# Two attention blocks and two feed-forward blocks on eight cores: the second unit's operand rows by matmul, the first unit's row maxima slot by slot in PSUM, new instruction orders on all engines

## The chip, the cores and the metric

One Trainium2 chip; the program runs on 8 cores, each with its own 8 of the 64 batch entries. No core talks to another. The metric is the device time of the slowest core in microseconds. A profile shows one execution on one core; its span runs from the first to the last instruction.

## The reference, cut to what matters

Four blocks with residual sums, all float32. `x` and `ctx` are 64 x 64 x 256.

```python
x = x + L0_xattn(layernorm(x), ctx, ctx)      # 8 heads, softmax over 256 keys, gamma scale
x = x + L0_ffn(layernorm(x))                  # top-4 of 16 experts + 1 shared, swiglu 256 -> 128 -> 256
x = x + L1_xattn(layernorm(x), ctx, ctx)      # projections, 8 heads of 32 columns, W_o
x = x + L1_ffn(layernorm(x))                  # bitlinear 256 -> 704 -> 256, int8-like activations, ternary weights
# L0_xattn, of interest here (8 heads, each 8 rows of the 64):
qk = einsum('bhdq,bhdl->bhql', q, k) / sqrt(8); sm = softmax(qk); out = gamma * einsum('bhql,bhdl->bhdq', sm, v)
```

## The kernel before, in words

**Units.** A core's 8 batch entries are 4 units of 128 rows (2 entries x 64 rows), numbered 0 to 3. Everything is done unit by unit, in steps that are named by unit, stage letter and number: 1H4 is step 4 of stage H of unit 1. Each engine runs its steps in the order that the table `ORDER` (L49) writes out for it, one after the other; semaphores make a step wait for what it needs, and everything behind it on that engine waits with it. So the order alone settles what can overtake what.

**Stages of a unit.** N loads inputs. A is the first layer norm and the splitting of x and ctx in a high and a low part. O (unit 0) or A, P (the others) make the operand rows: for each head its 8 rows, repeated as high, high and low parts (24 partition rows a head, four heads side by side on partitions; the 2 x 8 heads of a unit are four "slots" of four). For unit 0 that is 16 matmuls with the selector `move` (O, L1151) and a copy by ACT and one by DVE; for the others the parts are written to DRAM (`send_rows`, L437) and fetched back rearranged (`fetch_rows`, L449), unit 1's on ACT's queue (L622), the rest on SP's. K transposes ctx into `vpad`. H (L1171) makes scores of a slot in two PSUM buffers, from which DVE takes the negated row maxima (L856, one reduction of 128x1024 a step, 8 steps a unit). M (L1189, L876) splits the maxima in a high and a low part, transposes them, and for units 1 to 3 sends them by DMA into two further rows of the operand (L461). X (L1201) makes the transposed scores with the maxima subtracted: in unit 0 by 16 extra matmuls with `pick` and `mT_0` (L1222), in the others through the two further rows. ACT takes the exponential (L639), V (L1227) multiplies with the values into OD. G and F collect numerator and denominator; F ends the first block (DVE, L886). R is the second norm and the router. E (L1271), T (L1291), Z (L1298), with Y on DVE, are the experts in 9 groups (shared, then 8 pairs); Z adds into one PSUM buffer Y, which J reads after Z8. C is the third block (C0 to C10), D the fourth (D0 to D28). U on ACT and POOL splits the nine groups of expert weights; L loads weights, Q and S quantise the last block's. W (L1125) is a matmul of ones whose result nobody reads.

**Score buffers.** H, M, X, G, R, K, O, S, C and D on PE take PSUM buffers in turn, from a ring of two (S0, S1), and of three (with GU) until 0E0. `score_turn` (L1138) waits until the last user of the buffer is read, as `score_read` (L414) tells.

**What surrounds the change on PE.** Before, the first expert step follows the last maxima of unit 1 and the first scores of unit 2:

```
1H6[..] 0W21 0R1 0R3 1M0 2H0 0E0 0E1 1X0 0T0 0W22 0W23 0S0 0T1 1X2 1V0 0E2 ...
```

On DVE the matching stretch is `1H0 1H1 1H2 1H3 0F0 0Q0 0R0 1H4 1H5 0R1 1H6 1H7 0R2 1M0 0R4 2H0 2H1`; 0R2 is what 0E0 waits for.

Of the kernel before, what the change touches and what calls it, by code (L numbers as in the profile page):

```python
# [32 lines left out]
class Chain:  # L33
# [35 lines left out]
    0A0 0I1 0A1 0A2 0I0 0A3 0I4 0O1 1A0 1A2 0I3 0I5 1A1 0H0 1A3 0H1 2A0 0H2 0H3 0H4 0H5 0H6 0H7 0I2 2A2 0M0 2A1
    3A0 2A3 1H0 1H1 1H2 1H3 0F0 0Q0 0R0 1H4 1H5 0R1 1H6 1H7 0R2 1M0 0R4 2H0 2H1 3A2 0R5 0E0 0R6 0Y0 0E1 0Y1 0S0  # L70
    0Q3 0E2 0Y2 0E3 2H2 2H3 0Y3 2H4 2H5 3A1 0E4 0Y4 2H6 2H7 0E5 3A3 0Y5 2M0 0E6 0Y6 0Q4 0Q5 0E7 0Y7 0E8 0Y8 1F0
    0J0 0C0 1R0 0C1 1R1 0C4 1R2 1R4 3H0 3H1 1E0 0C6 1Y0 1R5 1R6 1E1 1Y1 0C7 1E2 1Y2 2F0 1E3 1Y3 3H2 3H3 0C9 2R0
    1E4 0C10 1Y4 1E5 2R1 3H4 1Y5 3H5 0D0 1E6 0D3 1Y6 3H6 3H7 1E7 0D4 1Y7 0D5 0D9 0D6 2R2 0D7 0D8 3M0 1E8 1Y8 2R4
    0D12 2E0 2Y0 0D10 0D14 0D13 0D15 2R5 2E1 2R6 2Y1 2E2 0D16 2Y2 1J0 0D28 1C0 2E3 2Y3 2E4 2Y4 1C1 1C4 2E5 2Y5
    2E6 2Y6 0D17 1C6 3F0 3R0 3R1 1C7 2E7 2Y7 2E8 2Y8 3R2 1C9 3R4 3R5 3R6 3E0 3E1 3Y0 3Y1 0D18 2J0 0D19 0D20 0D21
    0D26 0D22 0D27 3E2 3Y2 3E3 3Y3 2C0 1C10 2C1 3E4 3Y4 3E5 3Y5 1D0 2C4 3E6 3Y6 0D23 1D3 1D4 2C6 1D9 1D5 1D6 1D7
    1D8 2C7 2C9 3E7 3Y7 1D10 2C10 2D0 2D3 3E8 1D12 3Y8 1D13 2D4 2D5 1D14 1D15 2D6 1D16 2D7 2D9 2D8 1D17 1D28
    2D10 3J0 1D18 3C0 1D19 1D20 2D12 3C1 2D13 1D21 2D16 1D26 1D22 2D14 2D15 3C4 2D17 2D28 0D25 2D18 1D27 2D19
# [387 lines left out]

# [1008 lines left out]
```

## Time and profile before

| | |
|---|---|
| time, median of 3 runs | 225.95 us (225.74 to 226.06) |
| the profiled execution | 224.6 us; span of its slowest core, core 0, 222.6 us |
| spans of the eight cores | 219.6 to 222.6 us |
| busy on core 0 | PE 193.4 us (87%), DVE 164.4 (74%), ACT 111.4 (50%), POOL 38.4 (17%) |
| moved | 16.46 MB in 10139 packets |

The busy time of PE includes the matmuls of ones (W), and a matmul on PE at the lower granted clock (0.50 of 2.4 GHz) lasts longer than at 1.00. The profiled execution takes 2.0 us more than the span of its slowest core.

### The profile page before, as it was taken

What the parts mean: (1) busy time and instruction counts of PE and PEld (TensorE: products, weight loads), DVE (VectorE), ACT (ScalarE), POOL (GpSimd) and SP (SyncE); (2) the same over time, 40 slices, a digit from 0 to 9 for tenths busy, and PEclk for the clock granted to TensorE, in tenths of its full rate; (3) what the DMA queues carried; (4) which work ended last, traced back from release to release, by engine and by line L of the source; (5) the groups of instructions that cost most, each with busy time, mean ns of one, the idle gap of its engine ahead of it and who ended that gap; (6) DMA issues with size and microseconds to landing.
All of it is one profiled execution on the core that took longest, in us unless ns stands there. A gap on an engine that the chain in (4) does not pass through costs nothing.

```text
span 222.6 us, 3967 instructions; the slowest of 8 cores (219.6 to 222.6 us)
## 1 busy us (share of the span) xinstructions
PE 193.4 (87%) x1384; PEld 138.6 (62%) x1384; DVE 164.4 (74%) x450; ACT 111.4 (50%) x232; POOL 38.4 (17%) x43
## 2 busy tenths in 40 slices
PE   1768699966899999979989999999999999977784
PEld 0645574454657765646767777666867777854562
DVE  4896940299884996487899996624788779999873
ACT  3556458731778138666652345845542433533341
POOL 7428744580000000020000100000000010110100
PEclk9965555699679999999999999999999999999999
DMA  6999999568500002250100000001000000000001
GB/s 116 253 286 324 271 245 201 162 141 264 178 27 0 0 0 82 58 133 8 42 0 1 0 9 0 1 3 30 18 3 0 1 0 4 0 0 24 0 27 47
DMA packets 10139, 16.46 MB, mean 74 GB/s; under 512 B 2024, under 2 KB 7560, under 8 KB 9864
## 3 DMA queue, kind: packets, MB, share of 16 engines
q1 hardware_dynamic: 8856, 14.64, 23.8%
q10 hardware_dynamic: 1264, 1.57, 3.1%
q8 instruction: 11, 0.18, 0.4%
q14 instruction: 8, 0.07, 0.1%
HBM read 12.44 MB, written 2.88 MB: 69 GB/s over the span
## 4 chain that ended last, share of the span: by engine, by line
PE 50%; DVE 27%; issue 5%; DMA 5%; SPq 5%; ACT 5%; POOL 1%; ACTq 0%; DVEq 0%
PE GU L1287 15%; DVE mneg L862 9%; PE Y L1307 8%; PE OD L1238 6%; SPq L524 4%; DVE taken L894 3%; PE S L1214 3%; PE GU L1295 2%; DMA proj<-in_w_proj 2%; PE GU L1319 2%; DVE work L955 2%; DMA taken<-od_sb 2%; PE OD L1136 2%; PE S L1391 2%; ACT kmask L725 1%
## 5 line engine op out<-in xcount | busy, mean ns | idle before, releaser
L1287 PE MATMUL GU<-wgu_h,yT_split 128*128 128x512 f32 (+1 forms) x144 | 53.2, 418 | 0.3
L1307 PE MATMUL Y<-wd,work 128*128 128x256 f32 x136 | 35.1, 385 | 0.1
L862 DVE TENSOR_REDUCE mneg<-S 128x4 f32<-128x1024 f32 x27 | 32.1, 1219 | 2.4 <-PE S L1184 2.3
L1287 PEld LDWEIGHTS GU<-wgu_h,yT_split 128*128 128x128 f32 x144 | 27.6, 196 | 9.7 <-issue 2.4
L645 ACT ACTIVATE E<-S 128x1024 f32<-128x1024 f32 x30 | 29.7, 1026 | 7.5 <-PE S L1214 5.3
L1287 PE MATMUL GU<-wgu_l,yT_split 128*128 128x512 f32 (+1 forms) x72 | 28.3, 393 | 0.0
L1307 PEld LDWEIGHTS Y<-wd,work 128*128 128x128 f32 x136 | 23.9, 191 | 4.1 <-issue 0.8
L682 ACT ACTIVATE work<-GU 128x256 f32<-128x256 f32 (+1 forms) x36 | 13.4, 373 | 24.2 <-PE GU L1287 24.2
L939 DVE SCALAR_TENSOR_TENSOR work<-work,GU 128x256 f32<-128x256 f32 (+1 forms) x36 | 14.5, 402 | 12.6 <-ACT work L682 12.5
L691 ACT COPY work<-GU 128x256 f32<-128x256 f32 (+1 forms) x36 | 12.9, 362 | 21.1 <-PE GU L1295 20.7
L569 POOL TENSOR_TENSOR wgu_l<-late,wgu_h 128x1024 fp32r<-128x1024 f32 (+1 forms) x9 | 19.9, 2238 | 10.4 <-ACT wgu_h L605 10.4
L955 DVE SCALAR_TENSOR_TENSOR work<-work,cw,GU 128x128 f32<-128x128 f32 x64 | 19.3, 344 | 0.9
L1238 PE MATMUL OD<-E,vpad 128*32 128x256 f32 x256 | 19.6, 434 | 0.0
L560 POOL TENSOR_TENSOR c_rstd<-c_ve,mhalf 128x1 f32<-128x1 f32 x4 | 2.2, 547 | 78.1 <-DVE c_ve L830 78.1
L1287 PEld LDWEIGHTS GU<-wgu_l,yT_split 128*128 128x128 f32 x72 | 14.2, 198 | 1.7
L1295 PE MATMUL GU<-ident,work 128*128 128x128 f32 x68 | 14.0, 286 | 0.3 <-DVE work L955 0.2
L862 DVE TENSOR_REDUCE mneg<-GU 128x4 f32<-128x1024 f32 x5 | 6.1, 1219 | 10.0 <-PE S L1184 9.9
L1184 PE MATMUL S<-aug 24*128 24x256 f32 x108 | 9.6, 376 | 3.8 <-DVE mneg L862 2.2
L1295 PEld LDWEIGHTS GU<-ident,work 128*128 128x128 f32 x68 | 8.6, 142 | 5.0 <-DVE work L955 1.3
L1238 PEld LDWEIGHTS OD<-E,vpad 128*32 128x32 f32 x256 | 7.3, 119 | 6.7 <-issue 3.3
L1136 PE MATMUL Y<-ones 128*128 128x128 f32 x48 | 10.7, 366 | 0.8 <-DVE ones L780 0.8
L1214 PE MATMUL S<-aug 26*128 26x256 f32 (+1 forms) x120 | 10.4, 372 | 0.7 <-DVE yT_split L881 0.5
(206 smaller groups left out, 327.3 us busy)
## 6 DMA issues: line engine op xcount, KB each, us to landing
late<-in_w_gu SPq DMA_DIRECT2D x8, 512.0 KB, 7.1
wd<-in_w_d SPq DMA_DIRECT2D x1, 2176.0 KB, 12.6
aug<-rows SPq DMA_DIRECT2D x8, 192.0 KB
late<-in_w SPq DMA_DIRECT2D x1, 1408.0 KB, 7.9
rows<-xs SPq DMA_DIRECT2D x4, 256.0 KB, 5.2
aug<-rows ACTq DMA_DIRECT2D x4, 192.0 KB
taken<-od_sb SPq DMA_DIRECT2D x24, 32.0 KB, 1.9
late<-in_w SPq DMA_DIRECT2D x1, 640.0 KB, 7.5
```

Of the source, the lines that this page charges most:

```text
L569: pool.tensor_tensor(wgu_l[:, group(k)], stage_at[k % 4][:, 0:n], wgu_h[:, group(k)].bitcast(F32), ALU.subtract).then_inc(split_l.sem, 1)
L645: act.activation(E[m % 2][:, g0:g0 + 2, :, :].rearrange("p a b c -> p a (b c)"), score_buffer(u, "X", k)[:, :, :], ACT.Exp, scale=float(DH ...
L682: act.activation(th[m % 2][:, 0:gates], GU[m % 2][:, 0:gates], ACT.Tanh, scale=0.5)\
L862: dve.tensor_reduce(dst, score_buffer(u, "H", k)[:, :, :].rearrange("p v (c l) -> p v c l", c=2), AX.X, ALU.max, negate=True).then_inc(s1_ ...
L939: dve.scalar_tensor_tensor(g1[m % 2][:, 0:gates], th[m % 2][:, 0:gates], 1.0, GU[m % 2][:, 0:gates], ALU.add, ALU.mult).then_inc(g1_ready. ...
L955: ins = dve.scalar_tensor_tensor(h[m % 2][:, i * P:(i + 1) * P], g1[m % 2][:, i * P:(i + 1) * P], cw[u % 2][:, e:e + 1], GU[m % 2][:, (2 + ...
L1136: pe.matmul(idle, ones[:, :], ones[:, :], start=True, stop=True)
L1214: ins = pe.matmul(dst[i][:, v, c * L:(c + 1) * L], kaug[u % 2][r, s, c * P:(c + 1) * P], qaug[u % 2][r, s, :], start=True, stop=(u > 0))
L1238: ins = pe.matmul(OD[32 * g:32 * g + 32, half], vpad[u % 2][:, c, at:at + 32], E[m % 2][:, g, c, :], start=(s == 0 and c == 0), stop=(s % ...
L1287: ins = pe.matmul(GU[m % 2][:, 0:width], b[:, c, :], a[:, at:at + width], start=(i == 0), stop=(i == len(parts) - 1))
L1295: ins = pe.transpose(GU[m % 2][:, i * P:(i + 1) * P], h[m % 2][:, i * P:(i + 1) * P], ident[:, :])
L1307: ins = pe.matmul(Y[:, 0:L], hT[m % 3][:, i * P:(i + 1) * P], wd[:, e, :], start=(e == 0), stop=(e == NX - 1))
```

## The change

- Unit 1's operand rows are made like unit 0's: 16 matmuls on PE (1O0, 1O1), one copy by ACT, one by DVE. Its four writes to DRAM, its four fetches on ACT's queue and POOL's fill of `kaug[1]` go.
- Unit 0's row maxima are written into the PSUM buffer that their scores were in, split there slot by slot, transposed by PE in four steps (0M0 to 0M3), and added by DVE into the spare rows of the operand. The 32 matmuls with `pick` go; the X matmuls of unit 0 have 26 rows like the others. A score buffer of unit 0 is held until its slot's maxima are split.
- Two waits are added to the last block (ACT's step 12 and 14, DVE's step 22), and two go from the W steps.
- The orders of all five engines are new. On PE more W steps stand ahead of 0E0 (35 instead of 22), fewer at the end (12 instead of 24).

```diff
-    0N0 0N1 1N1 2N0 0L2 1N0 0L0 0L1 0I1 0L3 2N1 0L9 0L4 3N0 0L6 0L5 0L7 0L8 2A2 2A3 0I0 3N1 2P0 0L10 0L11 1M0
+    0N0 0N1 0L3 0L0 0I1 1N1 0L1 1N0 2N0 0L2 2N1 0L5 0I0 0L4 3N1 3N0 0L6 2A2 0L7 0L8 2A3 2P0 0L10 1M0 0L9 0L11
...
 ACT
+    0A2 0A3 0O0 0U0 1A2 0K0 0U1 0C2 0X0 0X1 1C2 0U2 0U3 1O0 2A2 1A3 0X2 0X3 0U4 0U5 2A3 0U6 0X4 0X5 1K0 0X6 0X7
+    0U7 0G0 0U8 2K0 0R2 0R3 3A2 1X0 1X1 1X2 1X3 0E0 1X4 1X5 0E1 3A3 0T0 0Q0 0T1 0E2 0E3 1X6 0T2 0T3 0Q1 0E4 1X7
...
 DVE
+    0I0 0A0 0I1 0A2 0A1 0A3 0I2 0O1 0I5 0H0 0H1 0I3 0H2 0H3 0M0 1A2 0M1 1A0 0I4 1A1 2A0 0H4 0H5 2A2 1A3 0M2 0H6
+    2A1 0H7 1O1 0M3 2A3 3A0 1H0 1H1 1H2 1H3 0F0 1H4 1H5 1H6 1H7 0R0 2H0 2H1 1M0 0R1 2H2 2H3 0R4 0R2 0R5 3A1 0E0
...
+    1D16 3J0 3C0 1D17 0D26 0D27 2D12 3C1 2D13 2D14 2D15 1D28 2D16 1D18 3C4 2D17 2D28 2D18 1D19 2D19 1D20 2D20
+    1D21 3C6 1D26 1D22 3C7 1D27 3C10 3D0 3D3 3D4 3D5 3D6 3D7 3D8 1D23 3D9 2D21 3D10 2D26 2D22 2D27 3D12 3D13
+    3D14 3D15 3D16 0D25 3D17 3D28 1D25 3D18 3D19 3D20 3D21 3D26 3D22 3D27 2D23 2D25 3D23 3D25
...
 PE
+    0W0 0W1 0W2 0W3 0W4 0W5 0O0 0O1 0H0 0W6 0W7 0W8 0W9 0W10 0K0 0H2 0W11 0C2 0W12 0M0 0M1 0X0 0W13 1C2 0H4 0W14
+    0W15 1O0 0M2 0W16 0X2 0V0 0H6 1O1 0V1 0X4 0W17 0M3 1K0 0X6 0V2 1H0 0V3 1H2 0G0 1H4 0W18 1H6 0W19 0W20 0W21
+    0W22 0W23 0W24 2H0 2K0 0W25 0W26 1M0 0W27 2H2 0W28 0W29 0R1 0R3 0W30 0W31 1X0 0W32 0W33 0W34 1X2 1V0 0E0 1X4
+    0E1 1V1 2H4 0T0 1V2 0E2 2H6 0T1 0Z0 0E3 1X6 0Z1 0T2 2M0 0T3 0E4 0E5 0Z2 0S0 1V3 2X0 0T4 0Z3 0T5 0E6 0E7 2X2
...
+    3Z5 1D14 3Z6 3T8 3Z7 3Z8 2D11 2D12 2D14 3C3 3C4 3C9 3W0 3C6 3W1 3C7 3C8 0D24 3W2 3W3 3W4 3W5 1D24 3W6 3W7
+    3D11 3W8 3W9 3D12 3D14 0D25 1D25 2D24 3W10 3W11 2D25 3D24 3D25
...
-                 "H": lambda: [(s1_read, u, k)], "M": lambda: [(mt_copied, u, 0)], "X": lambda: [(exp_ready, u, k)],
+                 "H": lambda: [(s1_read, u, k) if u or k % 2 else (mhl0_ready, 0, k // 2)], "M": lambda: [(mt_copied, u - 1, 0) if u else (mt0_copied, 0, k)], "X": lambda: [(exp_ready, u, k)],
...
+                kept = score_buffer(u, "H", k - k % 2)[:, 0, 0:8].rearrange("p (g c) -> p g c", c=2)
...
+                    dst = kept[:, g0:g0 + 2, :]
...
+                    chain.done(dve.tensor_copy(high.bitcast(F32R), kept))
+                    dve.tensor_tensor(low.bitcast(F32R), kept, high, ALU.subtract).then_inc(mhl0_ready.sem, 1)
...
+                    dve.wait_ge(mt0_ready.sem, mt0_ready.at(0, k))
+                    dve.tensor_tensor(qaug[0][:, k, :], qaug[0][:, k, :].bitcast(F32),
+                                      score_buffer(0, "M", k)[:, 0, 0:L], ALU.add).then_inc(mt0_copied.sem, 1)
...
-                    if u == 0:
-                        for i in range(2):
-                            for v in range(2):
-                                r = slice(64 * i + 32 * v, 64 * i + 32 * v + 8)
-                                ins = pe.matmul(dst[i][:, v, c * L:(c + 1) * L], pick[r, s, :], mT_0[r, :],
-                                                start=False, stop=True)
```

## Rows read from the trace of the kernel before

**Rows 1.** Span and mean granted clock, two of the eight cores.
```profile
core 0: 222.6 us, clock 0.916
core 1: 220.1 us, clock 0.930
```

**Rows 2.** Line L1287 (experts) on core 0, then core 1: ns min/median/max, start to end.
```profile
L1287 PE MATMUL GU<-wgu_h,yT_split x8: 415/604/629, 58.2 to 61.7; 128*128 128x256 f32 x4, 128*128 128x512 f32 x4
...
L1287 PE MATMUL GU<-wgu_h,yT_split x8: 415/606/628, 55.7 to 59.3; 128*128 128x256 f32 x4, 128*128 128x512 f32 x4
```

**Rows 3.** Busy time by stretch, core 0; granted clock, DMA share and GB/s stand last.
```profile
58.16:63.64 5.48, 5.44 (x27) 4.11 (x24) 5.17 (x17) 3.85 (x7) 0.00 (x0) 0.50 0.23 78
63.64:195.75 132.11, 128.82 (x919) 92.65 (x918) 101.58 (x286) 68.32 (x150) 6.04 (x11) 1.00 0.07 17
195.75:222.60 26.85, 18.66 (x145) 13.10 (x144) 20.08 (x68) 9.26 (x26) 2.44 (x5) 1.00 0.06 20
```

**Rows 4.** The chain that ended last, core 0, 42 to 53 us: start, us, what.
```profile
42.97 4.47 DVE mneg L862 x4
...
47.51 1.76 DVE taken L894
...
51.47 2.26 DVE mneg L862 x2
```

**Rows 5.** Timeline of core 0, 10 to 18 us.
```profile
10.04 1.22 DVE L852 CAST aug<-GU 128x1024 fp32r<-128x1024 f32 x1 [0.51 <-PE GU L1158]
...
13.19 2.05 PE L1319 MATMUL GU<-cx,proj 128*128 128x256 f32 x4 [1.17 <-DMA proj<-in_w_proj]
...
16.19 0.75 ACT L722 COPY v<-GU 64x256 f32<-64x256 f32 x2 [0.41 <-PE GU L1321]
...
17.32 1.11 ACT L725 COPY kmask<-GU 32x256 f32<-32x256 f32 x3
```

**Rows 6.** Timelines, 33 to 39 us: two rows of core 0, one of core 1.
```profile
33.43 1.93 PE L1238 MATMUL OD<-E,vpad 128*32 128x256 f32 x16
...
34.46 1.02 ACT L645 ACTIVATE E<-S 128x1024 f32<-128x1024 f32 x1
...
38.50 1.07 PE L1238 MATMUL OD<-E,vpad 128*32 128x256 f32 x16
```

**Rows 7.** Issues of the maxima's DMA; chain; DMA issues of the page (KB, us to landing).
```profile
L464 SPq DMA_DIRECT2D aug<-mT x6: 526/561/664, 58.0 to 131.5; - x6
...
92.14 1.95 DMA taken<-od_sb
...
wd<-in_w_d SPq DMA_DIRECT2D x1, 2176.0 KB, 12.6
```

**Rows 8.** Timeline of PE, core 0, 63 to 67 and 174 us.
```profile
63.41 0.71 PE L1136 MATMUL Y<-ones 128*128 128x128 f32 x4
...
65.13 0.51 PE L1214 MATMUL S<-aug 26*128 26x256 f32 x8 [0.26 <-ACT E L645]
65.57 1.07 PE L1238 MATMUL OD<-E,vpad 128*32 128x256 f32 x16
...
174.46 0.61 PE L1403 MATMUL S<-ident_bf,late 128*128 128x128 bf16 x6
```

**Rows 9.** Timeline of DVE, core 0, from 3J0 (first row) on; then line L1022.
```profile
195.75 0.41 DVE L962 TENSOR_TENSOR xr<-xr,Y 128x256 f32<-128x256 f32 x1
...
197.84 0.41 DVE L973 TENSOR_SCALAR z<-xr,c_mv,c_rstd 128x256 f32<-128x256 f32 x1
...
202.97 0.47 DVE L1097 SCALAR_TENSOR_TENSOR xr<-S,rs,xr 128x256 f32<-128x256 f32 x1
...
204.03 0.42 DVE L984 COPY late<-S 128x256 f32<-128x256 f32 x1 [0.16 <-PE S L1346]
...
L1022 DVE TENSOR_SCALAR late<-late,rs x8: 377/400/421, 170.8 to 217.4; 128x384 f32<-128x384 f32 x4, 128x320 f32<-128x320 f32 x4
```

More of the change, by code:

```diff
@@ L67 @@
+    3D24
     """,
     "DVE": """
[L69 to L78, printed above, removed]
@@ L441, in send_rows @@
             eng.wait_ge(ready.sem, ready.at(u))
-            eng.dma_start(rows[u - 1, :, :, first:second + 1:second - first, side, :].rearrange("h r c l -> (h r) c l"),
+            eng.dma_start(rows[u - 2, :, :, first:second + 1:second - first, side, :].rearrange("h r c l -> (h r) c l"),
                           xs[:, side, 0, :].bitcast(F32).unsqueeze(1).to_broadcast([P, 2, L]))\
@@ L445, in send_rows @@
             eng.wait_ge(low_ready[side].sem, low_ready[side].at(u))
-            eng.dma_start(rows[u - 1, :, :, PARTS[side][1][0], side, :].rearrange("h r l -> (h r) l"),
+            eng.dma_start(rows[u - 2, :, :, PARTS[side][1][0], side, :].rearrange("h r l -> (h r) l"),
                           xs[:, side, 1, :].bitcast(F32)).then_inc(rows_out[side].sem, 16)
@@ L602, in split_weights @@
                 if k >= NG - 2:
-                    act.wait_ge(rows_ready[0].sem, 1)
-                    act.wait_ge(rows_ready[1].sem, 1)
+                    for side in range(2):
+                        act.wait_ge(rows_ready[side].sem, rows_ready[side].at(1))
                 act.copy(wgu_h[:, group(k)], stage_at[k % 4][:, 0:n]).then_inc(split_h.sem, 1)
@@ L865, in head_slot @@
                     dve.wait_ge(s1_read.sem, s1_read.at(u, k))
-                    if u == 0:
-                        maxima = mneg[:, :, :].rearrange("p c (g s) -> p c g s", g=4)
-                        high, low = (mhl_0[:, :, :, 4 * i:4 * i + 4] for i in range(2))
-                    else:
-                        if u > 1:
-                            dve.wait_ge(mt_ready.sem, mt_ready.at(u - 1))
-                        maxima, high, low = mneg[:, :, :], mhl[:, :, 0, :], mhl[:, :, 1, :]
@@ L873, in head_slot @@
-                    chain.done(dve.tensor_copy(high.bitcast(F32R), maxima))
-                    dve.tensor_tensor(low.bitcast(F32R), maxima, high, ALU.subtract).then_inc(mhl_ready.sem, 1)
-            def maxima(u, k):
-                dve.wait_ge(mt_ready.sem, mt_ready.at(u))
+                    if k == 1:
+                        dve.wait_ge(max_zeroed.sem, 1)
+                    high, low = (mhl_0[s][:, :, :, 24 + i].rearrange("p c g -> p g c") for i in range(2))
+                    chain.done(dve.tensor_copy(high.bitcast(F32R), kept))
@@ new lines, in head_slot @@
+                    dve.tensor_tensor(low.bitcast(F32R), kept, high, ALU.subtract).then_inc(mhl0_ready.sem, 1)
+                if u > 0 and k == 7:
+                    dve.wait_ge(s1_read.sem, s1_read.at(u, k))
+                    if u > 1:
+                        dve.wait_ge(mt_ready.sem, mt_ready.at(u - 2))
+                    chain.done(dve.tensor_copy(mhl[:, :, 0, :].bitcast(F32R), mneg[:, :, :]))
+                    dve.tensor_tensor(mhl[:, :, 1, :].bitcast(F32R), mneg[:, :, :], mhl[:, :, 0, :], ALU.subtract)\
+                        .then_inc(mhl_ready.sem, 1)
@@ L1084, in last_block @@
                 if k in (18, 19, 20, 21, 22, 26, 27):
+                    if k == 22 and u >= 2:
+                        dve.wait_ge(hbt_ready.sem, hbt_ready.at(u - 2, 1))
                     if k == 18:
```

192 lines of the change are left out of this document (83 added, 109 removed).

## The prediction

> **What bounds the kernel now.** I read the view of the cores first, because the metric is the slowest of eight. Core 0 has a span of 222.6 us, core 1 of 220.1 [rows 1]. The line of the experts' matmuls tells why: its first matmul starts at 58.2 us on core 0 and at 55.7 on core 1 [rows 2]. From there to the end both cores need the same, 164.4 us (222.6 - 58.2, 220.1 - 55.7). So the end of this kernel is the start of 0E0 plus a constant, and the reader should judge every edit by one of two questions: does it move 0E0, or does it shorten what follows?
>
> What follows is PE's. Between 63.64 us and 3J0 at 195.75, PE is busy 128.82 of 132.11 us at the full clock, with 3.3 us idle; DVE is busy 101.58 there (77%) [rows 3]. In the 5.48 us after 0E0 PE ran at half clock [rows 3]. The last 26.85 us, from 3J0 on, are unit 3's chain of short operations through DVE, ACT and PE, with DVE busy 20.08 [rows 3].
>
> What sets 0E0 is DVE. The chain of waits has it reduce unit 1's scores from 42.97 us on: four reductions in 4.47 us (1.12 each), F with its reciprocal of 1.76, two more reductions from 51.47 [rows 4], and so on to 0R2. I call the start of the first of them D. On core 0, D is 42.97 and 0E0 is D + 15.2. PE can't give 1H0 earlier because that stands behind 0V2, and unit 0's exponentials and values run through ACT and PE in turn: a V step takes 1.93 us on core 0 at half clock, 1.07 on core 1 at 38.5 us, at full clock; an exponential takes 1.02 [rows 6].
>
> **Unit 1's rows by matmul.** Four writes and four fetches go, and POOL's fill. 1H0 did not wait for them, it stood behind 0V2, so by itself this gains nothing in D. Added are 16 matmuls and one copy each on ACT and DVE; DVE's took 1.22 us for unit 0 [rows 5]. DVE has idle time before D, which hides it. ACT's, about the same, is on its busy path to X2, and PE's matmuls lie between H6 and X4.
>
> **Maxima by slot.** X0 needs only slot 0's maxima, not all four. But it also stands behind 0C2 and takes the buffer of it: on PE and to ACT's first copy that is 3.0 us (13.19 to 16.19), and ACT's six copies end at 18.43, 2.2 us later [rows 5]. With 0H2 at about 14, 0C2 runs 14.9 to 18 and X0 comes at about 20.4. Then 1C2 and its copies, two weight splits and 1O0's copy stand on ACT ahead of 0X2. Following ACT's order with these durations I get 0X2 at 31 us if PE is at half clock and at 29 if at full, 1H0's first reduction at D = 43.6 or 39.2. The lowest end, with no wait of ACT on anything after 0X0, is 37.5. Before, D is 43.0 on core 0. The 32 removed matmuls and the 16 + 16 added ones nearly cancel on PE. For the slowest core I take D = 42.0, between the two clocks and nearer to the half clock, which core 0 had there [rows 6].
>
> **The new order ahead of 0E0.** This decides. DVE now does, from D: what it did up to 51.47 (8.5 us: four reductions, F, first norm step), then six reductions at 1.13 (1H4 to 1H7, 2H0, 2H1), 0.4 for the split of the maxima, 0.42 for 1M0: D + 16.1. Behind that 0R1, 2H2, 2H3, 0R4, 0R2: 0.4 + 2.3 + 0.75 + 0.42, so 0E0 has its operand at D + 20.0, not D + 14.9. And PE has put 1X0, 1X2 and 1V0 ahead of 0E0. 1X0 waits for the maxima's DMA: two issues of 0.56 us, then a landing like the 1.95 of another small one [rows 7], so D + 19.3. Then 0.5 for the matmuls, two exponentials until D + 21.9, 1.0 for 1V0: **0E0 starts at D + 22.9** in place of D + 15.2. With D = 42.0 that is 64.9, or 6.7 us later than 58.2.
>
> **What is no longer behind 0E0.** 1X0, 1X2 and 2H2 at 0.44 us each (start to start of one), 1V0 at 1.0, two W steps at 0.71, and 0D24 at 0.6, which goes behind 3Z8 [rows 8]: 3.6 us. The half clock after 0E0 costs 2.7 of its 5.48 us. PE is as sparse ahead of the new 0E0, in spite of thirteen more W steps, so I give back 1.0, between 0 and 2.7. Of the idle 3.3 us, DVE's relief by four reductions may recover 0 to 2.5; I take 1.2. So 3J0 comes at 64.9 + 137.6 - 3.6 - 1.0 - 1.2 = 196.7, against 195.75.
>
> The Trainium skill bears on the clock. Its page "TensorE: Matmul & The Clock Gate", section "Why this matters for your kernels", advises to have no idle gaps between bursts of matmuls; by it the waits for 1X0's maxima and exponentials are a risk for the clock at 0E0, and the sum would lose the 1.0 that I give back. The half clock in the stretch behind 0E0 [rows 3] agrees with that rule as far as one trace can.
>
> **The tail.** Behind 3J0 DVE now also does 0D26, 0D27 (0.40 and 0.38), 1D17 and 1D28 (0.15 and 0.5), and 3C3 stands on PE behind 2D14, whose buffer's turn takes it past 2D13. Counting DVE's list from 3J0: before, 3C1 is at +2.09 and 3C6 at +8.28 [rows 9]; now they are at +2.5 and, with 1.9 us of other units' steps between 3C4's end and it, at +9.3. So 1.0 us. At the very end 0D25 and 1D25 (0.47 each [rows 9]) stand ahead of 3D17 and 3D18, and 3D26 ahead of 3D22; with the waits that hide a part, 0.9. Together 1.9, between 0.8 (if the waits hide half of it and more) and 2.5.
>
> **wd last.** SP fetches the down weights (2176 KB) only after 1M0, at about D + 17.4. It took 12.6 us to land among other transfers [rows 7], so it is there at D + 30. 0Z0 needs it about 8.3 us after 0E0, D + 31. It is just hidden; if not, the excess is paid in full.
>
> **The sum.** 196.7 + 26.85 + 1.9 = 225.4 us of span against 222.6: +2.8. On the profiled execution's 224.6 that is 227.4. The median of 225.95 is 1.35 above that, which I carry over: 228.7.
>
> **The rivals.**
> *Half clock throughout (0.12).* D = 43.6, nothing recovered: 0E0 at 66.5, 3J0 at 200.5, end 229.3, and the median 232.6. For it: core 0 had that clock at 33 us [rows 6]. Against: core 1 had not.
> *wd late (0.12).* The transfer lands after D + 31, with w3's transfer beside it. Two us late gives 230.7.
> *Other side: the front gets faster (0.22).* D falls to 38.0, as ACT's order allows. 0E0 is then at 60.9 and with the full clock at once (-2.7) the end is 60.9 + 137.6 - 3.6 - 2.7 - 1.2 + 28.75 = 219.8, or 223.1 in the median. It decides from D = 39.2 down, where the sum of the forecast gives 222.6. For it: maxima by slot let ACT begin ten us earlier. Against: ACT's list between 0X1 and 0X2 eats it.
> *DVE is the bound (in the forecast's case).* If DVE and not PE set the middle, its relief counts: four reductions and 1.4 us sent behind 3J0, 5.9 us, in place of 3.6 + 1.2; 227.6. The Trainium skill, page "Perfetto Trace Analysis", section "Identifying the Most-Contended Engine", judges PE by its weight loads, not its matmuls. By it PE has 70% (92.65 of 132.11) and DVE with 77% is the fuller one [rows 3]. I give it one chance in ten, since PE's groups start 0.44 and 1.0 us apart with nothing between [rows 8].
> *No effect (0.06).* The terms cancel.
>
> **Numbers.** Forecast as summed: 0.48. Slower: 0.48 + 0.12 + 0.12 = 0.72; within 0.2%, which is about what a measurement here can tell from none: 0.06; faster: 0.22. The range reaches from the faster rival's 223.1, less its far end, to near the half-clock rival's 232.6: 223.8 to 232.2. The forecast's own is 226.5 to 230.8.
>
> **What would show it.** The first experts' matmul on the slowest core at 64 to 66 us; D at 39 to 44; 0X0 at about 20; 2H's four reductions ahead of 0R2; 3J0 to the end 28 to 29 us. It is wrong if D is under 39 us, if 0E0 comes less than 20 us after D, or if the stretch from 0E0 to 3J0 shrinks by more than 6 us.

## The result and the profile after

| | before | after |
|---|---|---|
| median (lowest to highest) | 225.84 us (225.34 to 226.06), 4 runs | 228.38 us (227.31 to 229.36), 4 runs |
| profiled execution | 224.6 | 228.59 |
| spans of the cores | 219.6 to 222.6 | 222.5 to 226.8 |

The ratio is 1.0107, interval 1.0082 to 1.0131: slower by 1.1%. The forecast was 228.7. Medians and numbers of runs count every execution; ratios and their intervals leave out slow ones, in which some cores have a lower clock and the time is some per cent longer. The view of the cores, three of eight:

```profile
core 0: 222.8 us, clock 0.946
core 1: 226.8 us, clock 0.916
...
core 6: 226.5 us, clock 0.920
```

Core 0 and core 1 differ by 4.0 us in span; before they differed by 2.5 [rows 1]. In what follows 0E0 the eight cores stood 0.7 us apart before (163.9 to 164.6 us) and stand 2.4 apart now (160.8 to 163.2). The windows of core 1 (columns as in [rows 3]) show where the time lies:

```profile
58.00:65.46 7.46, 6.91 (x49) 4.53 (x47) 3.77 (x11) 4.95 (x8) 0.00 (x0) 0.58 0.65 254
65.46:70.94 5.48, 5.48 (x61) 3.63 (x61) 2.94 (x10) 3.49 (x8) 0.00 (x0) 0.95 0.25 84
65.46:197.76 132.30, 128.29 (x894) 92.58 (x890) 99.65 (x288) 69.15 (x152) 5.53 (x10) 1.00 0.10 28
197.76:226.80 29.04, 19.45 (x128) 12.86 (x126) 21.41 (x71) 10.26 (x30) 2.88 (x5) 0.88 0.06 19
```

0E0 starts at 65.46 instead of 58.2 [rows 2]; the stretch from it to 3J0 is 132.30 instead of 137.6; the rest is 29.04 instead of 26.85, at a clock of 0.88 instead of 1.00 [rows 3]. So +7.3 - 5.3 + 2.2 = +4.2 us of span, on this execution's slowest core against the slowest of the profiled one before; the medians differ by 2.5. Ahead of 0E0 the clock is now 0.58, behind it 0.95; before, it was 0.50 behind it [rows 3].

The timeline of core 1 up to 0E0. PE, from 0X0 on:

```profile
18.22 0.58 PE L1204 MATMUL S<-aug 26*128 26x256 f32 x2 [0.43 <-ACT kmask L709]
...
42.42 3.48 PE L1232 MATMUL GU<-od_sb,take 128*128 128x256 f32 x8
...
60.56 0.80 PE L1204 MATMUL S<-aug 26*128 26x256 f32 x8
...
63.60 1.93 PE L1220 MATMUL OD<-E,vpad 128*32 128x256 f32 x16
65.46 0.58 PE L1269 MATMUL GU<-wgu_h,yT_split 128*128 128x256 f32 x1
```

D, the first reduction of unit 1's scores, is 39.80 on this core. G (L1232) takes 3.48 us; on the seven other cores it takes 1.97 to 1.99. DVE's F waits for it: the reciprocal starts at 46.01, D + 6.2, and started at D + 4.5 before [rows 4]. 1V0 takes 1.93, the half-clock duration of [rows 6]. 0E0 comes at D + 25.7.

D, 0E0, 3J0 and the end are read from the timelines of all eight cores, for both kernels and all experiments (us):

| | D | 0E0 - D | 3J0 - 0E0 | end - 3J0 |
|---|---|---|---|---|
| before | 39.8 to 43.0 | 14.9 to 15.8 | 137.0 to 137.6 | 26.8 to 27.0 |
| after | 38.0 to 40.6 | 22.0 to 25.7 | 132.2 to 132.5 | 28.5 to 30.8 |

Within after, 0E0 - D takes few values: 22.0 on cores 4 and 5, where the clock is 1.00 from D + 17 to 0E0; 23.9 to 25.1 on five cores, where it is 0.50 to 0.56 there; 25.7 on core 1, where it is 0.64 there and G too is at half clock.

The tail on DVE, core 1, for [rows 9]:

```profile
197.76 0.41 DVE L954 TENSOR_TENSOR xr<-xr,Y 128x256 f32<-128x256 f32 x1
...
200.11 0.41 DVE L965 TENSOR_SCALAR z<-xr,c_mv,c_rstd 128x256 f32<-128x256 f32 x1
...
207.12 0.42 DVE L976 COPY late<-S 128x256 f32<-128x256 f32 x1
```

3C1 is at +2.35 and 3C6 at +9.36 (forecast +2.5 and +9.3). But 3C6 depends on the clock: it is at +9.30 to +9.59 on six cores and at +8.64 on cores 4 and 5, whose clock stays at 1.00 over these 9 us. So about 0.7 of the 1.1 us that core 1 loses up to here is clock. The windows of core 6 from its 3J0 on, and the first long wait of PE in them:

```profile
195.65:204.65 9.00, 5.94 (x29) 3.71 (x28) 7.60 (x26) 3.52 (x10) 1.75 (x3) 0.77 0.00 0
204.65:208.65 4.00, 3.06 (x23) 2.30 (x22) 2.24 (x7) 0.37 (x1) 0.00 (x0) 0.50 0.00 0
208.65:226.50 17.85, 12.65 (x79) 8.88 (x77) 11.63 (x39) 6.44 (x19) 1.13 (x2) 0.79 0.09 31
```

```profile
198.95 0.71 PE L1310 MATMUL S<-proj,z 128*128 128x128 f32 x4 [1.31 <-DVE late L1063]
```

The clock is 1.00 over the first 4 us, 0.59 over the next 5 and 0.50 over the 4 behind them. Ahead of the fall PE is busy 2.13 of the first 4 us and idle for 1.31 us in one piece; before it was busy 2.57 of the same 4 us, its longest idle piece there was 0.87, and the clock stayed at 1.00.

### The profile page after: what moved, and what is told of

The parts are those of the page before. It is cut to its first block and busy times, and to the rows that moved or that the text cites. A ratio compares the mean times of both kernels' runs of the same rounds, so it can differ in the third digit from the quotient of the medians.

```text
span 226.8 us, 3955 instructions; the slowest of 8 cores (222.5 to 226.8 us)
## 1 busy us (share of the span) xinstructions
PE 197.0 (87%) x1372; PEld 140.6 (62%) x1372; DVE 169.7 (75%) x458; ACT 112.1 (49%) x233; POOL 37.9 (17%) x42
## 5 line engine op out<-in xcount | busy, mean ns | idle before, releaser
L1269 PE MATMUL GU<-wgu_h,yT_split 128*128 128x512 f32 (+1 forms) x144 | 52.0, 408 | 0.2
L1269 PEld LDWEIGHTS GU<-wgu_h,yT_split 128*128 128x128 f32 x144 | 27.0, 189 | 9.3 <-issue 3.5
L629 ACT ACTIVATE E<-S 128x1024 f32<-128x1024 f32 x27 | 26.8, 1025 | 5.0 <-PE S L1204 4.0
L1269 PE MATMUL GU<-wgu_l,yT_split 128*128 128x512 f32 (+1 forms) x72 | 27.6, 383 | 0.0
L849 DVE TENSOR_REDUCE mneg<-S 128x4 f32<-128x1024 f32 x20 | 24.0, 1220 | 4.1 <-PE GU L1173 2.9
L1289 PEld LDWEIGHTS Y<-wd,work 128*128 128x128 f32 x136 | 23.8, 190 | 3.5 <-ACT work L675 0.5
L559 POOL TENSOR_TENSOR wgu_l<-late,wgu_h 128x1024 fp32r<-128x1024 f32 (+1 forms) x9 | 20.4, 2275 | 12.7 <-ACT wgu_h L595 12.7
L1220 PE MATMUL OD<-E,vpad 128*32 128x256 f32 x256 | 19.5, 431 | 0.0
L1125 PE MATMUL Y<-ones 128*128 128x128 f32 x70 | 16.2, 382 | 1.1 <-DVE ones L766 1.1
L1125 PEld LDWEIGHTS Y<-ones 128*128 128x128 f32 x70 | 13.3, 273 | 2.6 <-DVE ones L766 1.1
L550 POOL TENSOR_TENSOR b_rstd<-b_ve,mhalf 128x1 f32<-128x1 f32 x4 | 2.2, 547 | 65.8 <-DVE b_ve L810 65.8
L595 ACT CAST wgu_h<-late 128x1024 fp32r<-128x1024 f32 (+1 forms) x9 | 8.8, 999 | 4.6 <-DMA late<-in_w_gu 4.6
L1173 PE MATMUL GU<-aug 24*128 24x256 f32 x32 | 4.9, 388 | 7.1 <-DVE mneg L849 3.8
## 6 DMA issues: line engine op xcount, KB each, us to landing
wd<-in_w_d SPq DMA_DIRECT2D x1, 2176.0 KB, 10.1
```

Source lines behind the costliest of these rows:

```text
L559: pool.tensor_tensor(wgu_l[:, group(k)], stage_at[k % 4][:, 0:n], wgu_h[:, group(k)].bitcast(F32), ALU.subtract).then_inc(split_l.sem, 1)
L629: act.activation(E[m % 2][:, g0:g0 + 2, :, :].rearrange("p a b c -> p a (b c)"), score_buffer(u, "X", k)[:, :, :], ACT.Exp, scale=float(DH ...
L849: dve.tensor_reduce(dst, score_buffer(u, "H", k)[:, :, :].rearrange("p v (c l) -> p v c l", c=2), AX.X, ALU.max, negate=True).then_inc(s1_ ...
L1125: pe.matmul(idle, ones[:, :], ones[:, :], start=True, stop=True)
L1220: ins = pe.matmul(OD[32 * g:32 * g + 32, half], vpad[u % 2][:, c, at:at + 32], E[m % 2][:, g, c, :], start=(s == 0 and c == 0), stop=(s % ...
L1269: ins = pe.matmul(GU[m % 2][:, 0:width], b[:, c, :], a[:, at:at + width], start=(i == 0), stop=(i == len(parts) - 1))
```

## The experiments

Every experiment but 7 has the code of the changed kernel and differs from it in orders alone (7 has the code of the kernel before, and differs from that in orders alone); the diffs show these, cut short. Line numbers in the rows of experiments are those of the changed kernel plus 2 (its table of orders has two more lines). W steps are renumbered where some are added. The phases on all cores:

| | D | 0E0 - D | 3J0 - 0E0 | end - 3J0 |
|---|---|---|---|---|
| 1 old rest, wd ahead of the rows | 38.0 to 40.7 | 16.9 to 21.7 | 137.7 to 142.9 | 27.0 to 27.5 |
| 2 1X2, 1V0 behind 0E0 | 38.0 to 41.7 | 19.5 to 21.1 | 135.1 to 136.7 | 27.9 to 31.4 |
| 3 old tail | 38.7 to 41.7 | 21.8 to 23.9 | 133.2 to 133.9 | 28.3 to 30.3 |
| 4 wd ahead of the rows | 36.2 to 40.5 | 28.3 to 32.5 | 132.0 to 133.6 | 27.9 to 31.0 |
| 5 old rest, wd late | 37.6 to 40.5 | 16.9 to 18.9 | 146.6 to 151.0 | 27.0 to 27.5 |
| 6 as 5, turn of buffers | 37.4 to 43.2 | 15.3 to 17.2 | 148.2 to 151.8 | 27.0 to 27.5 |
| 7 before, only the zone | 39.9 to 43.3 | 25.2 to 27.9 | 135.4 to 138.3 | 26.8 to 26.9 |
| 8 W in the tail | 38.1 to 45.4 | 21.8 to 25.7 | 131.9 to 132.4 | 27.9 to 28.5 |
| 9 early 0E0 | 38.2 to 44.8 | 15.3 to 17.2 | 146.9 to 152.6 | 27.9 to 28.1 |
| 10 as 8, wd behind the rows | 37.9 to 41.0 | 22.4 to 25.7 | 132.0 to 132.7 | 27.9 to 28.1 |
| 11 as 10, more W | 37.1 to 39.7 | 23.2 to 23.8 | 132.1 to 132.5 | 27.9 to 28.0 |
| 12 front alone | 37.9 to 40.3 | 15.3 | 143.3 to 145.4 | 26.9 to 27.2 |

The profiled executions of experiments 8 and 9 have one core that is late from D on: core 5 in experiment 8 (D at 45.4, span 231.3) and core 2 in experiment 9 (D at 44.8, span 242.0). Without it D is 38.1 to 40.7 in both, and 0E0 - D in experiment 8 is 21.8 to 23.9.

**1. The front of after, the rest of before.**

```diff
 PE, DVE, ACT, POOL, SP: after's order up to 1H0 / 3A0 / 0X7 / 0U8 / 0L8, then
+before's order of what is left  (SP: 0L9, wd, comes first)
```

> The changed kernel's code and its front as it is (PE up to 1H0, DVE up to 3A0, ACT up to 0X7, SP up to 0L8), and from there on the orders of before on every engine. Theory 1 (the order ahead of 0E0 and the tail give the loss, the front gives a little): D stays at 38 to 40.6 us, 0E0 falls back to D + 15.3, so 54 to 57 us, 3J0 to the end is 27 us again, and the time is about 2 us under before, 223.5 to 224.5. Rival (the new code itself costs, by its added VectorE work or by the held buffers): 0E0 comes later than D + 16 and the time is at or above before's 225.8.

231.97 us, ratio 1.0252 (1.0229 to 1.0275). A miss. Core 6 shows two waits of PE and one of ACT that neither kernel has:

```profile
57.99 0.58 PE L1175 MATMUL GU<-aug 24*128 24x256 f32 x2 [4.24 <-DMA aug<-rows]
...
60.25 0.55 PE L1271 MATMUL GU<-wgu_h,yT_split 128*128 128x256 f32 x1 [1.46 <-issue]
...
61.25 1.38 ACT L682 ACTIVATE w1q<-late 128x1408 bf16<-128x1408 f32 x1 [8.34 <-DMA late<-in_w]
```

The first is 2H0, whose rows were fetched behind wd. The second is 0E0: the profile names no releaser, but its matmuls write GU, and 2H0's scores in GU had not been reduced. Both got an experiment (4 and 6). The third is ACT at w1, which was fetched behind wd too. It bears on the stretch behind 0E0: on the four cores where this wait is 8.3 to 9.0 us the stretch is 140.8 to 142.9, on the others (3.3 to 5.0) it is 137.7 to 140.5.

**2. 1X2 and 1V0 back behind 0E0, on PE alone.**

```diff
-0W34 1X2 1V0 0E0 1X4
+0W34 0E0 1X2 1V0 1X4
```

> The changed kernel with one edit on PE's order: 1X2 and 1V0 stand behind 0E0 and no longer ahead of it; VectorE's order stays. Theory 1: 0E0 then waits for 0R2 and 1X0 alone and starts about 4 us earlier on the slowest core (D + 21 to 22 in place of D + 25.7), but 2.5 us of PE work stand behind it again and part of it at the lower clock, so the time falls by 0.5 to 1.5 us against the changed kernel, to about 227.4. Rival (PE's order there is immaterial, VectorE's alone sets the end): no change, 228.4.

227.81 us (226.66 to 230.05, 4 runs), ratio 1.0108 (1.0035 to 1.0180). 0E0 comes 2.5 to 4.6 us earlier after D, as expected, and the stretch behind it is 3 to 4 us longer: what is moved across 0E0 is paid on the other side. The expected gain of 0.5 to 1.5 us is not shown: the ratio is that of the changed kernel (1.0107), and its interval holds both the gain and none.

**3. The tail of before.**

```diff
 DVE from 3J0, PE from behind 3Z8, ACT from behind 3T8, POOL from behind 2D2:
+before's order of what is left
```

> The changed kernel up to 3J0 on VectorE, 3Z8 on PE and 3T8 on ScalarE; from there on the orders of before, with 0D26, 0D27, 1D17 and 1D28 ahead of 3J0 again. Theory 1 (1.9 us predicted, 2.2 measured for the tail): 3J0 to the end falls from 29.0 to about 27.0 us and the time to 226.4. Rival (the tail is a chain of latencies and the steps put into it are hidden; the lower clock at the end is what made it longer): under 0.7 us gained.

229.73 us, ratio 1.0141 (1.0097 to 1.0184). A miss: no gain. The tail stays at 28.3 to 30.3. The windows of core 4 from 3J0 on:

```profile
198.24:204.24 6.00, 4.39 (x25) 2.74 (x24) 4.20 (x15) 2.68 (x8) 0.83 (x2) 0.69 0.00 0
204.24:228.50 24.26, 17.78 (x128) 12.19 (x128) 16.05 (x52) 7.48 (x22) 1.68 (x3) 0.92 0.07 23
```

With before's order of steps, its 24 W steps among them, the clock on this core still falls to 0.69 right behind 3J0, where before had 1.00 [rows 3]. It falls on six of the eight cores within 13 us of 3J0; on cores 0 and 5 it stays at 1.00 for these 13 us, and the tail is still 28.6 and 28.3 us. The edit isn't clean, since some steps that before had ahead of 3J0 now stand behind it: 3C1 is at 3J0 + 2.98 to 3.28, against +2.09 before. So it says that putting back before's orders, and its W steps with them, isn't enough to give back before's tail; it doesn't say what DVE's order alone is worth.

**4. wd early.**

```diff
-0L7 0L8 2A3 2P0 0L10 1M0 0L9 0L11
+0L7 0L8 0L9 2A3 2P0 0L10 1M0 0L11
```

> The changed kernel with one edit on SP's order: the transfer of wd is issued right behind 0L8, some 20 us earlier, and not behind 1M0. Theory 1 (wd lands before 0Z0 needs it, just hidden): no change, 228.4 within 0.4. Rival (wd is late, or its traffic at 58 to 68 us delays the maxima's DMA): 1 to 2 us faster. Third: earlier, it slows the last weight groups and so D by up to 1 us.

235.92 us, ratio 1.0416 (1.0379 to 1.0453): 7.5 us slower than after, where I expected nothing. On core 0 PE waits at 2H0:

```profile
58.48 0.58 PE L1175 MATMUL S<-aug 24*128 24x256 f32 x2 [6.73 <-DMA aug<-rows]
```

With 2176 KB ahead of unit 2's rows PE stands 6.7 us for them, and 2H0 stands ahead of 0E0. The late wd of the change isn't only a risk, as I had it; it is what keeps the new order free of this wait.

**5 and 6. The front of after and the rest of before again, with wd late; then the turn of the buffers mended.**

```diff
 experiment 5, SP: after's order
 experiment 6, on top of it, PE:
-0G0 2K0 1H4 ... 1H6 0W21 0R1 0R3 1M0 2H0 0E0 0E1 1X0
+0G0 1H4 ... 1H6 0W21 0R1 0R3 2H0 1M0 0E0 0E1 2K0 1X0
 ACT: 2K0 behind 0E0 to match
```

> The code of the changed kernel with its orders up to unit 1's first scores, then the orders of the kernel before, as in the first experiment, but wd is now fetched behind unit 1's maxima and not ahead of unit 2's rows. My reading of the first experiment is that wd (2176 KB) ahead of those rows held back PE at 2H0 by 4 to 5 us on three cores. If so, 0E0 comes 17 to 19 us after D on all cores (that is 56.5 to 59.5), the stretch from 0E0 to 3J0 is near the 137.5 of before plus what wd may be late at 0Z0 (0 to 2), the tail 27.0, and the median 225.5 to 228. The rival is that the front itself is at fault (the half clock that it leaves behind, or the load of w12): then 0E0 stays 21 us after D on some cores and the median is over 229.

> The same kernel as the one just above, with unit 2's keys' transposition (2K0) sent behind 0E0 and 2H0 put ahead of 1M0 on PE, so that 2H0 takes the buffers S0 and S1 as in the kernel before, and not GU and S0. In the first experiment 0E0 stood 1.66 us with its matmuls ready, since it writes GU and DVE read the scores in GU last. If the turn of the buffers is the cause, 0E0 comes 1.5 to 2.0 us earlier than in the kernel above, at D plus 15.5 to 17, and the time is 1.5 to 2.0 us lower: 224 to 226. The rival, that the operand of 0E0 is late by itself, gives no difference.

238.22 us (ratio 1.0543, 1.0507 to 1.0579) and 238.54 us (1.0532, 1.0471 to 1.0594). The two halves of what I expected part here. 0E0 came as expected: at D + 16.9 on most cores in experiment 5, after an idle piece of 1.66 us, and at D + 15.3 in 6, after 0.55. So the turn of the buffers was worth 1.6 us. But nothing of it reached the end. ACT stood at w3, which is now behind wd, for 8.0 to 10.2 us on the cores of experiment 5 and for 6.7 to 9.1 in 6 (core 2 of experiment 5, ACT, then PE behind it):

```profile
67.08 1.48 ACT L688 ACTIVATE w3q<-late 128x1536 bf16<-128x1536 f32 x1 [8.61 <-DMA late<-in_w]
```

```profile
69.89 0.59 PE L1140 MATMUL S<-wabs,ones 128*128 128x3 f32 x2 [7.72 <-ACT E L631]
```

Before reads w3 on ACT right behind 0E0 (step 0Q1, at 60.0 us on core 0); after has that step behind 0T3, at 75.5. That move belongs to the late wd.

**7. The order around 0E0 alone, in the kernel before.**

```diff
 PE
-1H6 0W21 0R1 0R3 1M0 2H0 0E0 0E1 1X0
+1H6 0W21..0W24 2H0 0W25 0W26 1M0 0W27 2H2 0W28 0W29 0R1 0R3 0W30 0W31 1X0 0W32..0W34 1X2 1V0 0E0 0E1
 DVE
-1H5 0R1 1H6 1H7 0R2 1M0 0R4 2H0 2H1 3A2 0R5 0E0
+1H5 1H6 1H7 2H0 2H1 1M0 0R1 2H2 2H3 0R4 0R2 3A2 0R5 0E0
 ACT: 1X0 to 1X3 ahead of 0E0
```

> The code and all orders of the kernel before, with one part of the change alone: the order around 0E0. Unit 2's first four reductions, 1X0, 1X2, 1V0 and eleven more W steps stand ahead of 0E0 on PE, DVE and ACT. The prediction's working says that 0E0 comes D + 22.9 in place of D + 15.2 and that 3.6 us less stand behind it (here 3.0, as 0D24 is not moved), and the clock gives back 1 to 2.7. So: 0E0 6.5 to 10 us later at 64 to 67, the stretch from it to 3J0 131.5 to 134, the tail 26.9 as before, and the time 2 to 4 us above before, 228 to 230. If the loss of the whole change comes from elsewhere (wd, tail), this one is within 1 us of the kernel before.

237.72 us, ratio 1.0523 (1.0495 to 1.0551), 8 to 10 us above what I expected. Before's windows of [rows 3] from 0E0 to 3J0 add up to 137.6 with PE busy 134.26; the same window here, core 0:

```profile
67.68:205.16 137.48, 132.20 (x900) 95.67 (x896) 101.05 (x291) 67.28 (x151) 6.05 (x11) 0.97 0.06 16
```

0E0 comes 9.5 us later, PE has 2.1 us less to do behind it, and the stretch on this core is as long as it was: PE's idle time grows from 3.3 to 5.3 (on the eight cores the stretch is 135.4 to 138.3). Work that is taken out of a fixed order shortens it only where nothing else waits in that place. The moved steps alone don't give the 5.3 us that after gets back behind 0E0. They are part of it in the new order, where putting two of them back costs 3 to 4 us (experiment 2). One thing in this edit is not as in after: ACT quantises w1 and w2 (61.12 to 63.84 us on core 0) ahead of the exponentials that 1V0 waits for, and after does that behind 0E0. It may be why 0E0 - D is 25.2 to 27.9 here and not 22.9.

**8. More matmuls of ones in the tail.**

```diff
-3Z8 2D11 2D12 2D14 3C3 3C4 3C9 3W0 3C6 3W1 3C7 3C8 0D24
+3Z8 2D11 3W0 2D12 2D14 3W1 3W2 3W3 3W4 3C3 3W5 3C4 3C9 3W6 3W7 3C6 3W8 3C7 3W9 3W10 3C8 0D24
```

(and three more up to 3D24: 24 steps for 12)

> The changed kernel with 12 more matmuls of ones in the gaps of PE behind 3Z8 (24 W steps there in place of 12, the first of them 2 us earlier). The stretch from 3J0 to the end is 28.5 to 30.8 us in the changed kernel, with a granted clock between 0.50 and 1.00 in it, and 26.8 to 27.0 at a clock of 1.00 before. If the clock makes that difference, the stretch is 27.9 to 28.3 on all cores, at 0.98 to 1.00, and the time is 1 to 2 us lower than the changed kernel's: 226.5 to 227.5. If it is only DVE's order, the stretch stays at 28.5 or more and the time at 228.4.

226.20 us over 10 runs, ratio 1.0015 (0.9994 to 1.0036): no difference from before, 2.2 us better than after. Core 6 from its 3J0 on:

```profile
195.06:204.06 9.00, 6.54 (x46) 4.79 (x44) 8.19 (x28) 3.89 (x11) 1.75 (x3) 1.00 0.00 0
204.06:208.06 4.00, 3.68 (x41) 3.12 (x41) 3.05 (x12) 0.90 (x3) 0.25 (x1) 1.00 0.02 4
208.06:223.00 14.94, 9.52 (x69) 6.06 (x65) 10.16 (x34) 5.37 (x16) 0.89 (x2) 1.00 0.11 36
```

Against after's core 6: clock 1.00 for 0.77, 0.50 and 0.79, and 27.9 us for 30.8. DVE does the same in the same order, and 3C6 is at 3J0 + 8.64 on all cores. So of the tail's +1.6 to +4.0 us, 1.1 is left at the full clock (27.94 against 26.85) and the rest is the clock. The clock isn't kept everywhere: on cores 0 and 4 it is 0.63 and 0.62 from 3J0 + 9 to 3J0 + 13, and the tail is 28.5 and 28.4. The Trainium skill, page "TensorE: Matmul & The Clock Gate", section "Why this matters for your kernels", advises against idle gaps of PE between bursts of matmuls; these two sets of windows agree with it in direction.

**9. The early 0E0 in the changed kernel.**

```diff
 PE
-2H0 2K0 0W25 0W26 1M0 0W27 2H2 0W28 0W29 0R1 0R3 0W30 0W31 1X0 0W32 0W33 0W34 1X2 1V0 0E0
+0R1 0R3 2H0 1M0 0E0 0E1 2K0 1X0 0T0 0W24 0W25 0T1 1X2 1V0 0E2 1X4 0E3 0T2 0Z0 2H2
 DVE, ACT to match; SP: wd right behind 2P0; tail as in 8
```

> The changed kernel with more matmuls of ones in the tail, wd fetched right behind unit 2's rows, and the order around 0E0 of the kernel before: 2H0 ahead of 1M0 (so that 0E0 finds GU free), 1X0, 1X2, 1V0 and 2H2 behind 0E0, and w1, w2, w3 quantised later, as in the changed kernel. With the same front and this order 0E0 came at D + 15.3. If the late 0E0 is what the change loses, 0E0 comes at D + 15.3 to 17.2 (54 to 58), 5 to 7 us earlier than in the changed kernel, the stretch from it to 3J0 grows to 136 to 138.5, and the time is 1 to 3 us below the kernel before: 223 to 225. The rival is that the middle is given back in full by its own limits, as the kernel before has them in 137.5 us, and something of the order is worse: 226 or more.

240.88 us over 4 runs, against 226.67 for the kernel before; no interval could be formed, but all runs are above 236, where 223 to 225 was expected: a miss. 0E0 at D + 15.3 as expected (D + 17.2 on the late core), and the stretch behind it 9 to 15 us longer than the 137.5 of before. Two waits on core 4, together 9.6 us, can account for its 9.4: PE stood 2.42 us at 2H2 for exponentials (ACT quantised w1 and w2 first), and DVE 7.19 us for unit 1's attention result, as 1F0 stood ahead of 0E7:

```profile
96.10 1.75 DVE L888 RECIPROCAL taken<-taken 128x256 f32<-128x256 f32 x1 [7.19 <-DMA taken<-od_sb]
```

Both are of my order, so it says little on an early 0E0 as such. Experiment 12 has neither of the two.

**10 and 11. wd behind unit 2's rows; then seven more W ahead of 0E0.**

```diff
 experiment 10, SP, on top of 8:
-0L8 2A3 2P0 0L10 1M0 0L9 0L11
+0L8 2A3 2P0 0L9 0L10 1M0 0L11
 experiment 11, PE, on top of 10: 0W35 0W36 behind 0W29, 0W37 0W38 0W39 behind 0W31, 0W40 0W41 behind 1X2
```

> The changed kernel with more matmuls of ones in the tail and with one more change: wd is fetched right behind unit 2's rows, before w1 and w2 (at about 42 us), and not behind unit 1's maxima (at about 57). When wd stood ahead of those rows' writes, 2H0 waited 6.7 us for the rows. If it is only the rows that wd held back, this kernel has no wait at 2H0 and its time equals that of the same kernel with the late wd, 226.2 within 0.5. If wd's traffic in itself costs (the maxima's DMA for 1X0 lands later, w1 is late), 0E0 comes more than 23.9 us after D and the time is 227 or more.

> The kernel just above with seven more matmuls of ones ahead of 0E0: two before 0R1, three before 1X0, two before 1V0. In the changed kernel 0E0 comes 22.0 us after D on cores whose clock is 1.00 from D + 17 on, and 23.9 to 25.7 on those where it is 0.50 to 0.64 there. If more work on PE keeps the clock there, all cores show about 22 to 22.5 and the time is 0.5 to 1.5 us lower than the kernel just above. If the half clock comes from ahead of D + 17 (the wait of 1H4 for DVE), the share of cores at 23.9 and above stays, and the added matmuls cost up to 0.5.

10: 227.78 us over 10 runs, ratio 1.0045 (1.0013 to 1.0078), against 1.0015 of experiment 8. The 6.7 us wait is gone, as expected; on core 1 a wait of 0.69 us of 1X0 for its maxima is new. The time is above the 226.2 within 0.5 that I expected and meets the rival's 227, and 0E0 is at D + 25.2 to 25.7 on three cores. But core 3 of these has G at half clock (3.66 us), and cores 1 and 4 a clock of 0.50 from D + 17 to 0E0, as core 6 of after had with the late wd. The two intervals overlap, so whether the place of wd costs anything stays open.

11: 229.0 us over 6 runs, ratio 1.0140 (1.0091 to 1.0188), where 0.5 to 1.5 us less than in 10 was expected: a miss. In the profiled execution all cores have a clock of 1.00 from D + 17 to 0E0 and none is at 23.9 and above, and its 224.7 us is the lowest time of the changed kernel or any variant of it. But 0E0 comes at D + 23.2 to 23.8, 1.2 or more later than 22.0, and the other five executions took 227.7 to 229.7 us, with cores up to 227.9. Where those lost the time was not recorded. One execution shows that the clock can be kept up in the zone; the six together show no gain from it.

**12. The front alone.** As 6, with w1, w2, wd and w3 ahead of the maxima on SP.

```diff
-2P0 0L10 1M0 0L9 0L11 2M0 3A2 1G0 3A3
+2P0 0L10 0L9 0L11 1M0 3A2 2M0 3A3 1G0
```

> The front of the changed kernel (its code, unit 1's rows by matmul, maxima by slot, its order up to unit 1's first scores), then the order of the kernel before, the turn of the buffers mended as above, and SP's queue so that nothing waits for a weight: unit 2's rows, then w1 and w2, wd, w3, then unit 1's maxima, and the rest as before. In the two experiments with this order ACT stood 7 to 8.6 us for w3, which was behind wd and behind the maxima, and nothing else stood out. If those waits were all that was wrong, D is 38 to 41, 0E0 comes D + 15.3 (17.2 where the clock is half), the stretch from 0E0 to 3J0 is 137.6 as before and the tail 27.0: a span of 218 to 223 on all cores, and a time of 224 to 225.5, faster than both. The rival is that wd, fetched while unit 1's maxima are due, makes 1X0 wait (it waited 1.07 us for them in the experiment with the early 0E0): then the stretch is 139 to 141 and the time 226 to 228.

231.54 us, ratio 1.0279 (1.0245 to 1.0312). D is 37.9 to 40.3, 0E0 at D + 15.3 on all cores, the tail 27.0: three of four phases as expected, and 0E0 at 53.2 to 55.6 where before has 55.4 to 58.2. The rival came true, larger than I had priced it. PE on core 1, and its windows from 0E0 on:

```profile
63.13 0.80 PE L1206 MATMUL S<-aug 26*128 26x256 f32 x8 [3.74 <-DMA aug<-mT]
```

```profile
55.47:65.47 10.00, 5.98 (x27) 4.78 (x27) 5.03 (x16) 4.20 (x9) 0.00 (x0) 0.67 0.74 240
65.47:75.47 10.00, 9.35 (x60) 5.84 (x60) 4.40 (x12) 6.88 (x12) 0.00 (x0) 0.67 0.01 2
```

The maxima (16 KB each, issued at 55.4) land behind the 2176 KB of wd and the 704 KB of w3; 1X0 waits 3.74 us for them, PE is busy 5.98 of 10 us, and the clock is 0.67 for 20 us where before has 0.82 over its first 15. ACT also waits for w3, 3.4 us on core 1 (1.0 to 3.5 on the eight cores). Over the stretch on core 1 (144.85 us against 137.59) PE is idle 4.6 us more and busy 2.6 us more than before on core 0. The second is for the most part the clock, as only 2K0 is added behind 0E0.

## Why the prediction came out right

The direction and the main trade (a later 0E0 against a shorter stretch behind it) were foreseen; that 228.7 lies 0.3 us from 228.38 is luck. On the slowest core the terms missed by -2.2 (D), +2.8 (D to 0E0), +0.5 (the stretch) and +0.3 us (the tail), and the span came out 1.4 us longer than forecast (226.8 for 225.4). Against that stood the 1.35 us by which the median before lay above the profiled execution. They were carried over without a reason, and after the change the median lies 0.2 us below the profiled execution.

**D.** Taken as 42.0 on the slowest core, it was 39.80 there and 38.0 to 40.6 on all: 2.2 us too late. On that core the miss is 0X0 itself, at 18.22 for 20.4; from there to D it took 21.6 us, as the forecast's 20.4 and 42.0 have it. On the other cores 0X0 is at 17.6 to 21.2 and D follows 18.7 to 21.5 us later. D is under 39 on cores 0, 2 and 6, which the forecast named as a sign of being wrong; on the slowest core it isn't. No experiment divides the gain between the two new ways of making rows and maxima and wd's absence from the first 30 us; that stays open.

**From D to 0E0.** 22.9 forecast, 25.7 on the slowest core: 2.8 us too short. This is the step that was furthest off, and it cancels with D on the slowest core. The steps were counted rightly, but each at the full clock, and there the chain takes 22.0 (cores 4 and 5), 0.9 less than forecast. Core 1 adds 3.7 us at half clock: G at 3.48 for 1.97 makes F 1.7 late, 1V0 at 1.93 for 1.07 adds 0.9, and the last 1.1 lie in the short matmuls around 1X0 and 1X2 (1X0 takes 0.80 for the 0.51 of core 4, three W steps 1.65 for 0.94). The forecast priced half clock in this chain nowhere: its rival *Half clock throughout* has 0E0 at 66.5 with D at 43.6, which is 22.9 again.

**Behind 0E0.** -5.8 forecast, -5.3 measured. PE's busy time fell by 6.0 us (134.26 to 128.29), which agrees with 3.6 of moved work and 2.5 given back by the clock (0.95 for 0.50 over 5.48 us), where the forecast had 1.0. The idle time was not recovered: 132.30 - 128.29 = 4.0 us for 3.3, where I took 1.2 off. -3.6 - 2.5 + 0.7 = -5.4. That the moved work counts in full depends on the rest of the order, as experiment 7 shows.

**The tail.** +1.9 forecast, +2.2 measured on core 1, and right in size only. At the full clock (experiment 8) 3C6 is 0.4 us later than before, not 1.0, and from 3C6 to the end it takes 0.7 us more, near the 0.9 that the forecast had there: 1.1 together. The rest is a fall of the clock that the forecast did not have, 0.6 to 2.9 us by core. The change's list named fewer W steps at the end, and the forecast gave the clock there no term.

**wd.** Issued at 58.54 (D + 18.7), landed 10.1 us later at D + 28.9, first needed at 73.6 (D + 33.8): hidden, with more room than "just".

**The rivals.** *The front gets faster* had D at or below 39.2 as its point. Cores 0, 2 and 6 met it; core 6 (D = 38.34) still ended at 226.5, as the clock took it back ahead of 0E0 (25.1) and in the tail (30.8). Experiment 8, with the tail's clock back, lands at 226.2, between this rival's 223.1 and the forecast. *Half clock throughout* is what core 1 did in G and 1V0, without its late D. *wd late* did not happen in after. In experiments 1, 4, 5, 6 and 12 it was not wd that was late but smaller transfers behind it: rows, w1, w3 or maxima. *DVE is the bound* is not settled by an experiment. PE by its matmuls is busy 97% of the stretch in after and DVE 75%, which speaks for PE. In experiment 7 DVE lost 5.7 us and PE 2.1 in the stretch on core 0, and it shrank by 0.1: that fits neither as the only bound.

The loss itself: with the clock kept in the tail it is gone within the interval (226.2), so a lower clock in the tail accounts for 2.2 of the 2.5 us. That the clock fell because twelve W steps were taken away is not shown: with before's 24 in their old places (experiment 3) it fell as well. What is left is a draw between a D that is 2 us earlier, 7 to 10 us of later 0E0 after D, 5.3 us given back and 1.1 of tail at the full clock. No version here is shown to beat the kernel before. The new front with before's early 0E0 and no late transfer was never reached, as experiments 1, 5, 6, 9 and 12 each have a wait of their own; what that would give stays open.

## What to carry to other kernels

When an order is made anew, price each chain of short matmuls at both clocks, and look at the clock in the stretches in which filler matmuls were taken away or everything else was moved: here 12 more of them in the last 30 us were worth 2 us, while going back to before's tail, with as many of them in their old places, was worth nothing. A large transfer on a shared queue has a place that other orders lean on; before it is moved, list every later small transfer and ask who waits for it (here 6.7 us for rows, 3.7 for maxima, 8.3 and 8.6 for weights). A steady time between two points of a program belongs to its order as much as to the work in it; taking work out alone can give nothing, as on core 0 of experiment 7.

## What the runs showed of the hardware

- G's eight matmuls took 1.97 to 1.99 us on seven cores and 3.48 on the eighth in one execution of the changed kernel. In experiment 10's execution they took 1.99 on three cores, 2.39 and 2.40 on two and 3.66 to 3.75 on three. Which cores have the longer times differs from one profiled execution to the next; in the changed kernel and in experiments 3, 8 and 10 the slowest core is one of them.
- 16 KB transfers issued at 55.4 us, while 2176 KB and 704 KB were in flight on the same queue, had landed at about 63; the mean rate of the core then was 240 GB/s.
- Twelve more W steps (a matmul of ones each, about 0.25 us at full clock), set into the tail, where PE had idle pieces of 0.5 to 1.3 us, kept the granted clock at 1.00 over the first 13 us on six of eight cores, where it had been 0.50 to 0.82 in parts on every core.
